# First expert's weights loaded in the gate stage, a short last batch, bf16 counts, first rows in two transfers, last block in halves

## What was changed

Six things. In `prepare` VectorE copies the source indices of the first three chunks to a tile that lives on into `edges`, where GpSimd takes the first 48 gathers' indices from it; SyncE no longer loads those. The last batch of 7 tiles in `route` becomes one of 4 and one of 3. The one-hot choices, their sums and the two matrices that they are multiplied with are bf16. SyncE issues the loads of the first expert's weights and biases in `route`, behind the load of the last batch's rows, and VectorE splits the first of them at the end of that stage. In `experts` the first rows come in two transfers (112 partitions and 11), with no weights ahead of them. The limits and sums of the very last block are made in two halves, and GpSimd's last four scatters wait for one half each two.

```diff
# prepare
+            v.wait_ge(evacuated, 2 * ceil_div(B, 4))
+            nc.vector.tensor_copy(T["first_src"][:], src_cols[:, 0:3 * CHUNK_STEPS])
# edges, GpSimd
-                    pool.wait_ge(idx_loaded[i], 16 * n + 16)
+                    of = lambda g: T["first_src"][:, c * G + g:c * G + g + 1] if early(c, 3) else idx[i][:, g:g + 1]
+                    if not early(c, 3):
+                        pool.wait_ge(idx_loaded[i], 16 * n)
...
-                                                bass.IndirectOffsetOnAxis(idx[i][:, g:g + 1], 0)).then_inc(gathered[i], 16)
+                                                bass.IndirectOffsetOnAxis(of(g), 0)).then_inc(gathered[i], 16)
# edges, SyncE
             def indices(i, n, c):
-                if not early(c, 3):
+                if early(c, 3):
+                    return
+                if not early(c, 6):
                     sp.wait_ge(gathered[i], 16 * G * n)
# route
-    sizes = [U] * (NT // U)
+    sizes = [U] * (NT // U - 1) + [U - U // 2, U // 2]
...
-        tri = sb("tri_incl", [P, P])
+        tri, all_ones = sb("tri_incl", [P, P], BF16), sb("all_ones", [P, P], BF16)
...
-        hot_all, cum_all = sb("hot", [P, E * (2 * U + 1)]), sb("hot_sums", [P, E * (2 * U + 1)])
+        hot_all, cum_all = (sb(n, [P, E * (2 * U + 1)], BF16) for n in ("hot", "hot_sums"))
...
+            def first_expert():
+                sp.dma_start(F["w1_raw"][:], w1[0].rearrange("(k p) f -> p k f", p=P)).then_inc(F["w_loaded"], 16)
+                with nc.allow_non_contiguous_dma(reason="1024 and 256 biases, one per partition and column"):
+                    sp.dma_start(F["b1"][:], b1[0].rearrange("(k p) -> p k", p=P)).then_inc(F["w_loaded"], 16)
+                    sp.dma_start(F["b2"][:], b2[0].rearrange("(k p) -> p k", p=P)).then_inc(F["w_loaded"], 16)
+                sp.dma_start(F["w2_raw"][:], w2[0].rearrange("(k p) n -> p k n", p=P)).then_inc(F["w2_loaded"], 16)
...
                 if 2 < b + 2 < NB:
                     load(b + 2)
+                if b + 2 == last:
+                    first_expert()
...
-                    if b > 0 and u == 5:
+                    if b > 0 and u == min(5, k + 1):
                         give_slots(b - 1)
...
             choose(last)
             give_slots(last)
+            v.wait_ge(F["w_loaded"], 48)
+            nc.vector.tensor_copy(F["w1_high"][:].bitcast(F32R), F["w1_raw"][:]).then_inc(F["w1_masked"], 1)
+            v.wait_ge(F["w1_masked"], 1)
+            nc.vector.tensor_tensor(F["w1_low"][:].bitcast(F32R), F["w1_raw"][:], F["w1_high"][:], ALU.subtract)\
+                     .then_inc(F["w1_split"], 1)
...
-                nc.tensor.matmul(at, T["ones"][:], view(cum_all)[:, :, 0:k], start=False, stop=True).then_inc(counted, 1)
+                nc.tensor.matmul(at, all_ones[:], view(cum_all)[:, :, 0:k], start=False, stop=True).then_inc(counted, 1)
...
-                    if b > 0 and u == 3:
+                    if b > 0 and u == min(3, sizes[b] - 1):
                         count(b - 1)
# experts, SyncE
+                if first and i == 0 and b == 0:
+                    view, cut = D["buf"][0:z.block, :].rearrange("(t p) n -> p t n", p=PR), PR // 16 * 16
+                    sp.dma_start(xs[0][0:cut], view[0:cut]).then_inc(x_loaded[0], 16)
+                    sp.dma_start(xs[0][cut:PR], view[cut:PR]).then_inc(x_loaded[0], 16)
+                else:
+                    sp.dma_start(xs[b][:], D["buf"][ds(number(m, i, b) * z.block, z.block), :]
+                                 .rearrange("(t p) n -> p t n", p=PR)).then_inc(x_loaded[b], 16)
...
-            load_w1(0, 0, True)
-            load_w2(0, 0, True)
             all_blocks(sp, load_x)
# experts, ScalarE
-            limits(E * NB - 1)
+            for j in range(2):
+                act.wait_ge(side_ready, E * NB + j)
+                if j == 0:
+                    act.wait_ge(summed, E * NB - 1)
+                nc.scalar.activation(res[:, 2 * j:2 * j + 2, :], side[:, 2 * j:2 * j + 2, :], ACT.Copy, scale=1e4)\
+                         .then_inc(res_ready, 1)
# experts, VectorE: test_last and add_last are test_y and add_x on half of the tiles
-                    if b == 0 and f == 1 and first and i == 0:
-                        split_w2(0, 0, True)
...
-            split_w1(0, 0, True)
+            split_w2(0, 0, True)
             normalise(0, 0, 0, True)
             split_x(0, 0, 0, True)
             all_blocks(v, one)
-            test_y(E * NB - 1)
-            add_x(E * NB - 1, NB - 1)
+            for j in range(2):
+                test_last(j)
+            for j in range(2):
+                add_last(j)
# experts, GpSimd
+                    if last and t == 2:
+                        pool.wait_ge(summed, blk + 2)
```

More of the change, by code:

```diff
@@ L685, in _ @@
             sp.wait_ge(zeros_set, 2)
-            in_threes(sp, 3, 3 + ZC, with_zeros)
+            in_threes(sp, 3, 6, with_zeros)
+            in_threes(sp, 6, 3 + ZC, with_zeros)
             in_threes(sp, 3 + ZC, DC - 1, with_edges)
@@ L1036, in _, with first_weights, route @@
             in_threes(pe, C - 1, C, lambda chunks: group(chunks, last=True))
-def route(nc, z, x, gate_w, gate_b, T, D, acc, out):
+def first_weights(nc, z, ctx):
+    sb = lambda name, shape: ctx.enter_context(nc.sbuf_tensor(name, shape, F32))
+    w1_shape, w2_shape = [P, z.k1, z.hidden], [P, z.k2, z.dim]
+    return {"w1_raw": sb("w1_raw", w1_shape), "w2_raw": sb("w2_raw", w2_shape),
+            "w1_high": sb("w1_high0", w1_shape), "w1_low": sb("w1_low0", w1_shape),
+            "b1": sb("b1s0", [P, z.k2]), "b2": sb("b2s0", [P, z.k1]),
+            "w_loaded": z.semaphore("w_loaded0"), "w2_loaded": z.semaphore("w2_loaded"),
+            "w1_masked": z.semaphore("w1_masked"), "w1_split": z.semaphore("w1_split")}
+def route(nc, z, x, gate_w, gate_b, w1, b1, w2, b2, T, D, acc, out, F):
     NT, E, K, U, W, R = z.node_tiles, z.experts, z.k1, z.turn, z.row, z.slot_row
     TR, XR, RR = 3, 4, 6
-    sizes = [U] * (NT // U)
+    sizes = [U] * (NT // U - 1) + [U - U // 2, U // 2]
     assert sum(sizes) == NT and z.last_rows < P
@@ L1254, in _ @@
             nc.vector.tensor_scalar(tri[:], T["iota"][:, 0:P], T["part"][:, 0:1], None, ALU.is_ge)
+            nc.vector.memset(all_ones[:], 1.0)
             for k in set(sizes):
@@ L1340, in _, with experts @@
                 pool.wait_ge(sent[i], sent_by(max(range(i, NB, RR))))
-def experts(nc, z, w1, b1, w2, b2, T, D, out):
+def experts(nc, z, w1, b1, w2, b2, T, D, out, F):
     E, NB, K1, K2, TB, PR = z.experts, z.blocks, z.k1, z.k2, 4, z.slot_tile
@@ L1358, in experts @@
         assert K1 * z.hidden == K2 * z.dim and NB == 4 and z.dim == M * P
-        w1s, w2s = sb("w1_raw", [P, K1, z.hidden]), sb("w2_raw", [P, K2, z.dim])
-        w1_highs, w1_lows = ([sb(f"w1_{n}{i}", [P, K1, z.hidden]) for i in range(2)] for n in ("high", "low"))
+        w1s, w2s = F["w1_raw"], F["w2_raw"]
+        w1_highs, w1_lows = ([F[f"w1_{n}"], sb(f"w1_{n}1", [P, K1, z.hidden])] for n in ("high", "low"))
         w2_highs, w2_lows = ([sb(f"w2_{n}{i}", [P, K2, z.dim]) for i in range(2)] for n in ("high", "low"))
-        b1s = [sb(f"b1s{i}", [P, K2]) for i in range(2)]
-        b2s = [sb(f"b2s{i}", [P, M]) for i in range(2)]
+        b1s = [F["b1"], sb("b1s1", [P, K2])]
+        b2s = [F["b2"], sb("b2s1", [P, M])]
         xs = [sb(f"slot_rows{b}", [PR, TB, R]) for b in range(NB)]
@@ L1373, in experts @@
         psT, psH, psY = ps("exp_psT", 2), ps("exp_psH", HR), ps("exp_psY", 2)
-        w2_loaded, w1_masked, w1_split, w2_masked, w2_split, x_masked, relu_ready, h_raw_ready = map(sem, (
-            "w2_loaded", "w1_masked", "w1_split", "w2_masked", "w2_split", "x_masked", "relu_ready", "h_raw_ready"))
-        w_loaded, y_saved = pair("w_loaded"), pair("y_saved")
+        w2_masked, w2_split, x_masked, relu_ready, h_raw_ready = map(sem, (
+            "w2_masked", "w2_split", "x_masked", "relu_ready", "h_raw_ready"))
+        w2_loaded, w1_masked, w1_split = F["w2_loaded"], F["w1_masked"], F["w1_split"]
+        w_loaded, y_saved = [F["w_loaded"], sem("w_loaded1")], pair("y_saved")
         x_loaded = [sem(f"slots_loaded{b}") for b in range(NB)]
@@ L1419, in _, with load_w1 @@
             b2_v = b2.rearrange("e (k p) -> (e k) p", p=P)
-            def load_w1(m, i, first=False):
+            def load_w1(m, i):
                 e = 2 * m + i
[L1424 to L1427, removed]
+                sp.wait_ge(w1_split, e)
+                sp.wait_ge(yT_ready, (e - 1) * NB * M)
+                sp.sem_inc(z.passed, 1)
                 sp.dma_start(w1s[:], w1_v[ds(e * K1, K1)].rearrange("k p f -> p k f")).then_inc(w_loaded[i], 16)
@@ L1431, in load_w1, with load_w2 @@
                     sp.dma_start(b2s[i][:], b2_v[ds(e * M, M)].rearrange("k p -> p k")).then_inc(w_loaded[i], 16)
-            def load_w2(m, i, first=False):
+            def load_w2(m, i):
                 e = 2 * m + i
```

(49 more changed lines are left out.)

## The program it belongs to

```python
h = layernorm(x) @ Wn.T + bn                       # a row for each node
a = leaky_relu(sum((h[src] + (edge_attr @ We.T + be)) * attn, -1), 0.01)
a = softmax of a over the edges of each target node
x = x + relu(segment_sum(h[src] * a[:, None], dst))

t = layernorm(x)
probs = softmax(t @ gate_w + gate_b)               # 8 experts
idx, prb = argmax(probs), max(probs)
pos = place of the node in its expert's list       # by a running count
kept = pos < 1954                                  # ceil(1.25 * 12500 / 8)
buf[idx, pos] = t
ybuf = relu(buf @ w1 + b1) @ w2 + b2               # 256 -> 1024 -> 256
x = x + nan_to_num(ybuf[idx, pos] * prb * kept)
```

## Where the time went without the edit

| What | us |
|---|---|
| time, median of three runs | 3263.82 |
| time of the profiled execution | 3262.45 |
| its span | 3260.6 |
| `edges`: first index transfer issued by SyncE | 178.47 |
| `edges`: first gather started by GpSimd | 181.72 |
| `route`: start of the next to last and of the last batch's scatters | 2450.54, 2460.14 |
| `experts`: first instruction of SyncE | 2478.72 |
| `experts`: first matmul on the slot rows | 2501.02 |
| transfers, issue to landing, median: first weights' kind, 1024 KB | 7.3 |
| the same: output rows of a gate batch, 896 KB | 5.0 |

### Profiler output for the unedited kernel

How to read it: one execution, slowest core, us unless ns; L and a number is a source line. 1 busy time by engine, 2 the same in 40 slices (tenths; PEclk the granted TensorE clock), 3 DMA queues, 4 the chain that set the end, 5 groups by cost and what they waited for, 6 DMA issues and landing times. The chain is left out here.

```text
span 3260.6 us, 56815 instructions
## 1 busy us (share of the span) xinstructions
PE 2523.6 (77%) x9051; PEld 1726.6 (53%) x9051; DVE 2100.6 (64%) x9680; ACT 1908.1 (59%) x4945; POOL 1905.7 (58%) x1950
## 2 busy tenths in 40 slices
PE   6837677677777777777777777765894999999997
PEld 5624343344444444444444444432793888888886
DVE  6656666666666666666666666664783666666664
ACT  3545566566566666566566565664772656565554
POOL 4057777777777777777777777777362222222222
PEclk9966767767677776667667776677656999999999
DMA  6666666666666666666555555544483122222210
GB/s 185 194 178 172 166 171 176 172 172 170 171 171 171 171 178 168 168 177 169 159 158 158 159 158 159 159 110 116 154 261 105 46 51 62 70 61 69 72 31 15
DMA packets 440117, 459.06 MB, mean 141 GB/s; under 512 B 88900, under 2 KB 370554, under 8 KB 439863
## 3 DMA queue, kind: packets, MB, share of 16 engines
q0 software_dynamic: 109776, 244.14, 27.5%
q1 hardware_dynamic: 303107, 186.24, 20.0%
q10 hardware_dynamic: 26980, 26.23, 2.6%
HBM read 388.34 MB, written 76.38 MB: 143 GB/s over the span
## 5 line engine op out<-in xcount | busy, mean ns | idle before, releaser
L616 POOL DMA_INDIRECT gathered<-node_rows,chunk_src x1664 | 1590.3, 956 | 610.8 <-issue 465.5
L1013 PE MATMUL sums<-gathered,onehot 128*128 128x257 f32 x3328 | 1420.2, 556 | 463.4 <-DVE node_sums L864 195.6
L1013 PEld LDWEIGHTS sums<-gathered,onehot 128*128 128x128 f32 x3328 | 769.7, 265 | 931.6 <-issue 386.6
L943 ACT ACTIVATE onehot<-dist,prob,neg_prob 128x128 f32<-128x128 f32 x1664 | 805.6, 484 | 505.7 <-PE sums L1013 499.3
L864 DVE TENSOR_TENSOR node_sums<-sums,node_sums 128x257 f32 x1560 | 648.4, 416 | 67.2 <-DVE node_sums L864 33.8
L932 ACT ACTIVATE dist<-iota,neg_pos 128x128 f32<-128x128 f32 x1664 | 643.7, 387 | 8.2 <-issue 8.1
L1687 POOL DMA_INDIRECT out<-slot_out,slot_rows x128 | 181.5, 1418 | 607.7 <-DVE slot_out L1645 409.1
L712 DVE CUSTOM_DVE_ANT_0 edge_rows<-edge_rows,we_attn 128x128 f32<-128x128 f32 x1568 | 433.2, 281 | 6.5 <-DMA edge_rows<-in_edge_attr 6.5
L1591 DVE TENSOR_TENSOR h_low<-h_raw,h_high 128x492 fp32r<-128x492 f32 x256 | 169.6, 669 | 255.1 <-ACT h_high L1558 255.1
L861 DVE SCALAR_TENSOR_TENSOR node_sums<-node_sums,factor,sums 128x257 f32 x104 | 50.2, 482 | 419.0 <-PE sums L1013 231.0
L1555 ACT ACTIVATE h_raw<-exp_psH,b1s 128x492 f32<-128x492 f32 x256 | 174.0, 680 | 111.3 <-PE exp_psH L1490 100.8
(11 more groups left out here) (219 smaller groups left out, 3093.6 us busy)
## 6 DMA issues: line engine op xcount, KB each, us to landing
edge_rows<-in_edge_attr SPq DMA_DIRECT2D x195, 512.0 KB
gathered<-node_rows,chunk_src POOLq DMA_INDIRECT x1664
w_raw<-in_L_ffn_w SPq DMA_DIRECT2D x16, 1024.0 KB, 7.3
expert_rows<-zeros SPq DMA_DIRECT2D x64, 249.8 KB
slot_rows<-expert_rows SPq DMA_DIRECT2D x32, 499.7 KB
node_rows<-node_row ACTq DMA_DIRECT2D x13, 903.0 KB, 7.9
node_x<-in_x ACTq DMA_DIRECT2D x13, 896.0 KB, 5.6
out<-slot_row SPq DMA_DIRECT2D x13, 896.0 KB, 5.0
```

The source lines that it names most:

```text
L616: pool.indirect_dma_start(rows[i][:, g, 0:W], None, D["table"][:, :], bass.IndirectOffsetOnAxis(idx[i][:, g:g + 1], 0)).then_inc(gathered[ ...
L943: nc.scalar.activation(onehot[:, g % RING, :], dist[:, g % RING, :], ACT.Relu, scale=neg_prob[i][:, g:g + 1], bias=prob[i][:, g:g + 1]).th ...
L1013: nc.tensor.matmul(sums[g % RING][:, 0:S], onehot[:, g % RING, :], rows[i][:, g, 0:S], start=True, stop=True).then_inc(step_summed, 1)
```

## Timing with the edit

Run time stayed within half a per cent, down by 0.45%.

The kernel took 3248.97 us, the median of six runs (3246.37 to 3250.02), against 3263.32 us for six of the kernel before: a ratio of 0.9955, with a 95% interval of 0.9943 to 0.9968. That is 14.4 us faster; 21.5 were forecast.

The account below looks back on a forecast made before the run. TensorE was taken to bound the experts, GpSimd's row transfers the edges and the gate stage's end. Stages run in sequence, so savings add: 12 + 3.4 + 3 + 3, put as 21.5 us; predicted 3242 us, between 3235 and 3251.

Parts of the forecast that it names:

- The prediction said 12: Expert start, the largest term: with nothing ahead of the first slot rows, TensorE starts some 12 us earlier.
- The estimate of 4 to 5 us for the 500 KB: Expert start: first slot rows take 4 to 5 us, going by the table's 5.0 us for 896 KB.
- The rival that it named: Slot rows take 14 us for their own small rows; gate stage held up 10 us; about 3268 us, no separate chance.
- the matmuls behind it follow without gaps: Expert stage: once TensorE starts some 12 us earlier, its later matmuls run on without gaps.
- Gate stage: Gate stage: bf16 counts shorten GpSimd's waits for slots, less the cost of one more batch; net 3 us.
- 4 us from the counts: Gate stage: bf16 counts shorten TensorE's count and VectorE's wait, 0.3 us a batch, 4 us in all.
- less 1 for the extra batch: Gate stage: one more batch costs GpSimd about 1 us.
- The forecast that the shorter last batch brings nothing: Gate stage's end: the shorter last batch gains nothing, as GpSimd is busy without a break to 2468.8.
- Edge start: Start of edge stage: indices already in SBUF spare the first gather's wait; 3.4 us, reaching the end of the stage.
- End: Kernel end: in halves, the output's first half is added about 3 us earlier, and GpSimd follows.

Follow-up runs that it names:

- the second set of runs: The changed kernel and the kernel before, both run once more with no edit; the changed kernel took 3249.72 us, ratio 0.9953 (0.9936 to 0.9969).

## Afterwards

### Why the prediction had the direction right, and why a third of its gain did not come

**Main cause of the gain.** The expert stage starts its matmuls 12.8 us earlier: 9.6 us after its first transfer instead of 22.4. The prediction said 12, and put all of it down to the 2 MB of weights that stood ahead of the rows. The size was right, that reason only the larger part of it, and that the two agreed was luck. With the weights in the gate stage, but the rows in one transfer, the first matmul came 14.7 us after the stage's first transfer; with the rows in two transfers, but the weights ahead of them, after 17.9. So with the rows whole, taking the weights away is worth 7.7 us; cutting them into 112 and 11 partitions then is worth another 5.1. The estimate of 4 to 5 us for the 500 KB came from transfers of 128 partitions; a transfer of 123 runs at 72 GB/s and takes 9.3. The cut, which the prediction passed over, made its estimate come true. The rival that it named, slot rows that are slow for themselves and not for the weights, was half true: they were slow for their 123 partitions as well.

**The step that failed: "the matmuls behind it follow without gaps".** The 739 us in which TensorE works through the experts grew by 5.1 us in the mean of two profiles, and this is most of what is missing from the forecast. The larger part is a pause of 2.9 to 3.0 us where TensorE's loop over pairs of experts jumps back; in one of the two profiles another 1.6 us were lost right behind it, at a granted clock of 0.58. The pause was in both profiles of the changed kernel and in neither of the kernel before. With 13 small matmuls put into TensorE's program where it waits anyhow, the pause vanished, and the block across the jump took 23.2 us instead of 26.2 to 27.7. So it is the place of that loop in the program that decides. The bf16 counts, which the trace shows with 26 matmuls and 26 weight loads fewer ahead of it, are what can have moved it; no run put them alone back. The other 1.5 us are 0.03 to 0.07 us more in each of the blocks. An unused tile of 984 bytes changed the blocks of the even experts by another 0.07, so tile addresses can do that much; that they did it between the two kernels is not shown, and the cause of the 1.5 us stays open.

**Gate stage.** Forecast: 4 us from the counts, less 1 for the extra batch, 3 net. Measured: 2.7. The counts gave more, and something unforeseen took it back. The first scatter of the 13th batch, the last that is alike in both kernels, came 5.3 us earlier after the stage's first scatter, as GpSimd no longer waited for slots; that the bf16 counts did this is read from their matmuls (one pass of 208 ns instead of two of 431), and no run tried it alone. From there to the end it took 3.0 us more: 0.7 for the extra batch, and 2.3 as GpSimd's work was held up while VectorE split the weights beside it. With the weights and their split taken out of the stage, it was 2.2 to 2.3 us shorter. The forecast that the shorter last batch brings nothing stood: GpSimd is busy without a break there.

**Edge start.** Forecast: 3.4 us, all of it kept. The first gather starts 3.3 us earlier after the stage opens. The stage is 3.2 us shorter in the mean of two profiles, and 2.6 in the mean of six with the changed edge stage, which scatter over 3.0 us; so most of the gain is likely kept, and that all of it is kept is not shown.

**End.** Forecast: 3 us. Measured: 2.6, as the halves of VectorE's and ScalarE's steps overlap.

**The sum.** The forecast's own terms, 12 + 3.4 + 3 + 3, make 21.4 us; it put 21.5. Measured, 12.8 + 2.7 + 3.2 + 2.6 make 21.3, so the sum would have held; less the 5.1 us that the matmuls lost, it is 16.2. The timed medians say 14.4 and, in the second set of runs, 17.0.

### What to carry to other kernels

Before crediting a transfer's wait to what stands ahead of it in the queue, read its own rate in the trace: a busy share of one or two tenths at 72 GB/s says that the shape of the transfer is slow, and it will be slow alone too. Work that is moved into a stage "beside" its bounding engine should be looked at for what it shares with that engine: here 3.5 us of VectorE held GpSimd up for 2.3. And where an engine runs without a gap for hundreds of microseconds, a change that only shifts its program or its tiles can still cost a few us there, so look at the jump of its loop and at the time of one block before and after.

### What the hardware showed that was not expected

- Pause at a loop's jump: TensorE idle for 2.9 to 3.1 us in five profiles with the loop in one place of its program, and not at all in three with it in another (the two of the kernel before and the one with 13 matmuls added). A DMA queue of the kind "instruction" moved 46 packets in the five and 45 in the three.
- Clock after a short pause: behind four pauses of 2.87 to 3.07 us without matmuls the granted clock was 0.58 to 0.68 over 4 us, and 18 matmuls took 5.67 to 5.84 us; behind a fifth, of 2.88 us, it stayed at 1.00 and they took 4.27.
- VectorE and GpSimd: beside a copy of 2048 columns of 1.24 us a GpSimd instruction of 0.17 us took 1.08, and beside a subtraction of 2.29 us a scatter's descriptors took 2.36 us instead of 0.99, ending 0.87 us behind the subtraction.
- A transfer's partitions: 123 of them moved at 69 to 76 GB/s, with one or two tenths of the DMA engines busy, and 112 of them at 320 to 380 GB/s.
- Tile addresses: 984 unused bytes ahead of the weights changed a block of rows from 23.10 to 23.17 us of TensorE for every second expert.
